# New stage orders for four engines in the pipelined first part of a four-layer graph network

## The diff under test

The twelve tables of the fill, the turn and the drain hold the same pairs in another order. No stage, wait, buffer or instruction is added or removed. The tables of the tail (TAIL_*) are only wrapped in other lines. In the diff the four tables of the turn are whole, those of the fill and two of the drain are cut, and DRAIN_DVE and DRAIN_POOL, reordered in the same manner, are left out.

```diff
@@ -352,150 +352,153 @@
         BATCH_STAGES = ("scores", "transpose", "attend", "aggregate", "mix", "probs_high", "sums_out", "exp",
                         "max", "probs_low", "attention_scale", "attention_out")
         TURN_PE = (
-            ("attend", 1), ("neighbours", -3), ("aggregate", -5), ("scores", 4), ("scores", 5), ("transpose", 3),
-            ("attend", 2), ("queries", 2), ("scores", 6), ("keys", 2), ("aggregate", -4), ("attend", 3),
-            ("transpose", 4), ("mix", -5), ("scores", 7), ("aggregate", -3), ("hidden", -3), ("aggregate", -2),
-            ("transpose", 5), ("mix", -4), ("attend", 4), ("mix", -3), ("mix", -2), ("values", 2), ("transpose", 6))
+            ("attend", 1), ("neighbours", -3), ("scores", 4), ("transpose", 3), ("queries", 2), ("attend", 2),
+            ("aggregate", -5), ("scores", 5), ("scores", 6), ("keys", 2), ("attend", 3), ("transpose", 4),
+            ("aggregate", -4), ("mix", -5), ("hidden", -3), ("aggregate", -3), ("attend", 4), ("mix", -4),
+            ("transpose", 5), ("aggregate", -2), ("scores", 7), ("mix", -3), ("values", 2), ("transpose", 6),
+            ("mix", -2))
         TURN_ACT = (
-            ("v_first", 1), ("probs_high", 2), ("exp", 3), ("v_second", 1), ("agg_high", -3), ("x1_high_0", -1),
-            ("x1_high_1", -1), ("probs_high", 3), ("sums_out", -5), ("exp", 4), ("q_high", 2), ("k_high", 2),
-            ("q_full", 2), ("sums_out", -4), ("probs_high", 4), ("exp", 5), ("sums_out", -3), ("exp", 6),
-            ("hidden_out_0", -3), ("probs_high", 5), ("sums_out", -2), ("hidden_out_1", -3), ("x2_apply", -2))
+            ("v_first", 1), ("probs_high", 2), ("exp", 3), ("v_second", 1), ("x1_high_0", -1), ("agg_high", -3),
+            ("x1_high_1", -1), ("probs_high", 3), ("exp", 4), ("sums_out", -5), ("q_high", 2), ("k_high", 2),
+            ("q_full", 2), ("probs_high", 4), ("sums_out", -4), ("exp", 5), ("exp", 6), ("sums_out", -3),
+            ("hidden_out_0", -3), ("hidden_out_1", -3), ("probs_high", 5), ("sums_out", -2), ("x2_apply", -2))
         TURN_DVE = (
             ("max", 0), ("agg_low", -4), ("attention_scale", -2), ("probs_low", -1), ("attention_out", -2),
-            ("max", 1), ("attention_scale", -1), ("attention_out", -1), ("k_low", 1), ("second_sum", -3), ("max", 2),
-            ("probs_low", 0), ("x2_stats", -3), ("x2_moments", -3), ("x1_stats", -1), ("attention_scale", 0),
-            ("probs_low", 1), ("hidden_stats_0", -4), ("x1_moments", -1), ("attention_out", 0), ("max", 3),
-            ("v_left", 1), ("probs_low", 2), ("attention_scale", 1), ("hidden_stats_1", -5), ("attention_out", 1))
+            ("max", 1), ("hidden_stats_1", -5), ("attention_scale", -1), ("k_low", 1), ("max", 2),
+            ("attention_out", -1), ("probs_low", 0), ("second_sum", -3), ("x2_stats", -3), ("x2_moments", -3),
+            ("x1_stats", -1), ("attention_scale", 0), ("x1_moments", -1), ("probs_low", 1), ("max", 3),
+            ("attention_out", 0), ("hidden_stats_0", -4), ("v_left", 1), ("probs_low", 2), ("attention_scale", 1),
+            ("attention_out", 1))
         TURN_POOL = (
-            ("x1_low_0", -2), ("x1_low_1", -2), ("xt_high", 2), ("x1_biased", -3), ("q_low", 1), ("first_sum", -1),
-            ("xt_low", 2), ("x2_rstd", -3), ("x1_rstd", -1), ("x1_apply", -1), ("v_third", 1))
+            ("x1_low_0", -2), ("x1_biased", -3), ("q_low", 1), ("first_sum", -1), ("x1_low_1", -2), ("x2_rstd", -3),
+            ("xt_high", 2), ("x1_rstd", -1), ("xt_low", 2), ("x1_apply", -1), ("v_third", 1))
 
         FILLED, DRAINED = 5, G - 2
 
         FILL_PE = (
             ("keys", 0), ("queries", 0), ("scores", 0), ("values", 0), ("scores", 1), ("keys", 1), ("queries", 1),
-            ("transpose", 0), ("scores", 2), ("scores", 3), ("values", 1), ("attend", 0), ("transpose", 1),
...
-            ("transpose", 21), ("mix", 12), ("attend", 20), ("mix", 13), ("mix", 14), ("values", 6),
-            ("transpose", 22))
+            ("transpose", 0), ("scores", 2), ("values", 1), ("scores", 3), ("attend", 0), ("transpose", 1),
+            ("anorm_t", 0), ("queries", 2), ("transpose", 2), ("keys", 2), ("attend", 1), ("transpose", 3),
...
         FILL_ACT = (
-            ("k_high", 0), ("q_high", 0), ("weights_high", 0), ("v_first", 0), ("exp", 0), ("q_high", 1),
-            ("q_full", 1), ("k_high", 1), ("probs_high", 0), ("v_second", 0), ("exp", 1), ("exp", 2),
...
-            ("sums_out", 14), ("hidden_out_1", 1), ("x2_apply", 2))
+            ("weights_high", 0), ("k_high", 0), ("q_high", 0), ("v_first", 0), ("exp", 0), ("v_second", 0),
+            ("q_high", 1), ("k_high", 1), ("q_full", 1), ("probs_high", 0), ("exp", 1), ("v_first", 1), ("exp", 2),
+            ("probs_high", 1), ("q_full", 2), ("probs_high", 2), ("exp", 3), ("q_high", 2), ("v_second", 1),
...
         FILL_DVE = (
-            ("clear_keys", 0), ("mask", 0), ("q_low", 0), ("max", 0), ("weights_low", 0), ("v_left", 0),
-            ("degrees", 0), ("max", 1), ("k_low", 1), ("max", 2), ("probs_low", 0), ("attention_scale", 0),
-            ("attention_out", 0), ("scale_adjacency", 0), ("probs_low", 1), ("v_left", 1), ("max", 3), ("anorm_t", 0),
...
-            ("attention_scale", 17), ("hidden_stats_0", 0), ("probs_low", 18), ("attention_out", 17))
+            ("clear_keys", 0), ("weights_low", 0), ("mask", 0), ("q_low", 0), ("max", 0), ("v_left", 0),
+            ("degrees", 0), ("max", 1), ("scale_adjacency", 0), ("max", 2), ("probs_low", 0), ("k_low", 1),
+            ("v_left", 1), ("attention_scale", 0), ("probs_low", 1), ("attention_out", 0), ("max", 3),
+            ("anorm_t", 0), ("probs_low", 2), ("attention_scale", 1), ("attention_out", 1), ("attention_scale", 2),
...
         FILL_POOL = (
-            ("xt_high", 1), ("xt_low", 1), ("split_adjacency", 0), ("q_low", 1), ("v_third", 0), ("degree_power", 0),
-            ("xt_high", 2), ("xt_low", 2), ("q_low", 2), ("late_split", 0), ("v_third", 1), ("xt_high", 3),
...
+            ("xt_high", 1), ("split_adjacency", 0), ("xt_low", 1), ("degree_power", 0), ("v_third", 0), ("q_low", 1),
+            ("xt_high", 2), ("xt_low", 2), ("late_split", 0), ("q_low", 2), ("xt_high", 3), ("v_third", 1),
+            ("xt_low", 3), ("first_sum", 0), ("x1_rstd", 0), ("x1_apply", 0), ("v_third", 2), ("x1_low_0", 0),
...
         DRAIN_PE = (
-            ("attend", 57), ("neighbours", 11), ("aggregate", 51), ("scores", 60), ("scores", 61), ("attend", 58),
-            ("transpose", 59), ("mix", 51), ("aggregate", 52), ("scores", 62), ("transpose", 60), ("aggregate", 53),
-            ("attend", 59), ("mix", 52), ("hidden", 11), ("aggregate", 54), ("mix", 53), ("transpose", 61),
-            ("attend", 60), ("aggregate", 55), ("mix", 54), ("scores", 63), ("transpose", 62), ("attend", 61),
...
-            ("neighbours", 15), ("hidden", 14), ("neighbours", 16), ("hidden", 15), ("hidden", 16))
+            ("attend", 57), ("scores", 60), ("aggregate", 51), ("scores", 61), ("transpose", 59), ("attend", 58),
+            ("mix", 51), ("aggregate", 52), ("scores", 62), ("attend", 59), ("transpose", 60), ("aggregate", 53),
+            ("scores", 63), ("neighbours", 11), ("mix", 52), ("aggregate", 54), ("mix", 53), ("transpose", 61),
+            ("attend", 60), ("hidden", 11), ("aggregate", 55), ("transpose", 62), ("attend", 61), ("mix", 54),
...
         DRAIN_ACT = (
-            ("v_first", 15), ("probs_high", 58), ("exp", 59), ("agg_high", 11), ("v_second", 15), ("sums_out", 51),
-            ("x1_high_0", 13), ("probs_high", 59), ("exp", 60), ("sums_out", 52), ("x1_high_1", 13), ("sums_out", 53),
...
```

More of the change, by code:

```diff
@@ L377, in build @@
             ("keys", 0), ("queries", 0), ("scores", 0), ("values", 0), ("scores", 1), ("keys", 1), ("queries", 1),
-            ("transpose", 0), ("scores", 2), ("scores", 3), ("values", 1), ("attend", 0), ("transpose", 1),
-            ("anorm_t", 0), ("attend", 1), ("transpose", 2), ("queries", 2), ("keys", 2), ("transpose", 3),
-            ("attend", 2), ("scores", 4), ("scores", 5), ("values", 2), ("scores", 6), ("scores", 7), ("attend", 3),
-            ("transpose", 4), ("transpose", 5), ("attend", 4), ("keys", 3), ("row_bias", 0), ("transpose", 6),
@@ L397, in build @@
-            ("transpose", 22))
-        FILL_ACT = (
-            ("k_high", 0), ("q_high", 0), ("weights_high", 0), ("v_first", 0), ("exp", 0), ("q_high", 1),
-            ("q_full", 1), ("k_high", 1), ("probs_high", 0), ("v_second", 0), ("exp", 1), ("exp", 2),
[L401 to L416, removed]
-            ("sums_out", 14), ("hidden_out_1", 1), ("x2_apply", 2))
@@ L440, in build @@
-        FILL_POOL = (
-            ("xt_high", 1), ("xt_low", 1), ("split_adjacency", 0), ("q_low", 1), ("v_third", 0), ("degree_power", 0),
-            ("xt_high", 2), ("xt_low", 2), ("q_low", 2), ("late_split", 0), ("v_third", 1), ("xt_high", 3),
```

(138 more changed lines are left out.)

17 lines of the change are left out of this document (removed), and 79 rows, old and new, of tables (DRAIN_ACT, DRAIN_DVE, DRAIN_POOL, FILL_POOL).

## The computation

```python
# x: 64 graphs of 128 nodes x 128 features; adj: 128 x 128, shared by all graphs
def _L0_gnn_ref(h, W, adj):                      # masked attention, 4 heads of 32
    qkv = h @ W
    ...
    mask = jnp.where(adj == 0, -jnp.inf, 0.0)
    scores = jnp.einsum('bhid,bhjd->bhij', q, k) / np.sqrt(HEAD_DIM) + mask
    attn = jax.nn.softmax(scores, axis=-1)
    out = jnp.einsum('bhij,bhjd->bhid', attn, v)
    ...
def _L1_gnn_ref(x, W, adj, bias):                # diagonal, upper, lower part of adj
    h = jnp.einsum('bjf,kfo->kbjo', x, W)
    out = einsum(adj_0, h[0]) + einsum(adj_1, h[1]) + einsum(adj_2, h[2])
    return out + bias[None, None, :]
def _L2_gnn_ref(features, A, W1, b1, g1, be1, W2, b2, g2, be2):
    ...                                          # A_hat = normalised adjacency
    agg = jnp.einsum('nm,bmd->bnd', A_hat, features)
    x = agg.reshape(-1, d)
    h = jax.nn.relu(_batchnorm(x @ W1.T + b1, g1, be1))   # mean, var over all 8192 rows
    out = h @ W2.T + b2
    out = _batchnorm(out, g2, be2)
    ...
def _L3_gnn_ref(x, adj, ...):                    # two graph layers, then LSTMs over windows of 1 to 4
    ...
x = _layernorm(x + _L0_gnn_ref(x, L0_gnn_W, adj), axis=-1)
x = _layernorm(x + _L1_gnn_ref(x, L1_gnn_W, adj, L1_gnn_bias), axis=-1)
x = _layernorm(x + _L2_gnn_ref(x, adj, ...), axis=-1)
x = _layernorm(x + _L3_gnn_ref(x, adj, ...), axis=-1)
```

## The kernel as it stood

| | |
|---|---|
| median of 3 runs | 366.23 us (364.86 to 366.44) |
| span of the profiled execution, slowest core | 362.6 us (8 cores: 361.1 to 362.6) |
| own time of the profiled execution | not recorded apart from its span; the timed runs are 2.3 to 3.8 us longer than the span |
| TensorE matmul busy | 345.6 us, 95% |
| ScalarE busy | 304.3 us, 84% |
| VectorE busy | 294.4 us, 81% |
| GpSimd busy | 232.3 us, 64% |

### Its profile

How to read it: one execution, slowest core, us unless ns; L and a number is a source line. 1 busy time by engine, 2 the same in 40 slices (tenths; PEclk the granted TensorE clock), 3 DMA queues, 4 the chain that set the end, 5 groups by cost and what they waited for, 6 DMA issues and landing times. The chain is left out here.

```text
span 362.6 us, 9487 instructions; the slowest of 8 cores (361.1 to 362.6 us)
## 1 busy us (share of the span) xinstructions
PE 345.6 (95%) x2813; PEld 291.6 (80%) x2813; DVE 294.4 (81%) x1417; ACT 304.3 (84%) x762; POOL 232.3 (64%) x368
## 2 busy tenths in 40 slices
PE   8998899999999999999999999999999998999994
PEld 3765698898998998989999899888764447679994
DVE  6779899899999998999999999987675436447766
ACT  2778799899999999999999999996779955578774
POOL 7347898988889787898888987789610003700232
PEclk9999999999999999999999999999999999999997
DMA  3369665353563634637436354300007000000001
GB/s 94 80 159 219 186 166 136 79 127 89 118 157 100 155 88 118 156 87 167 108 99 163 96 125 103 73 2 4 1 2 231 0 0 2 0 3 1 0 2 58
DMA packets 19300, 32.22 MB, mean 89 GB/s; under 512 B 4017, under 2 KB 5426, under 8 KB 19122
## 3 DMA queue, kind: packets, MB, share of 16 engines
q1 hardware_dynamic: 19106, 31.43, 35.2%
q10 hardware_dynamic: 144, 0.20, 0.2%
HBM read 11.43 MB, written 0.52 MB: 33 GB/s over the span
## 5 line engine op out<-in xcount | busy, mean ns | idle before, releaser
L1484 ACT ACTIVATE work_a<-work_a 128x128 f32<-128x128 f32 x256 | 82.2, 409 | 0.9 <-DVE work_a L1649 0.8
L1649 DVE CUSTOM_DVE_ANT_0 work_a<-bank,mask 128x128 f32<-128x128 f32 x256 | 58.9, 286 | 0.6 <-issue 0.4
L1258 PE MATMUL bank<-w_l,work_a 128*128 128x128 f32 x384 | 52.2, 279 | 0.7 <-ACT work_a L1445 0.7
L1258 PEld LDWEIGHTS bank<-w_l,work_a 128*128 128x128 f32 x384 | 47.1, 191 | 1.1 <-ACT work_a L1445 0.8
L1571 DVE SCALAR_TENSOR_TENSOR probs_lo<-bank,probs_hi 128x512 f16<-128x512 f32 x64 | 43.6, 682 | 0.5 <-ACT probs_hi L1439 0.4
L1439 ACT ACTIVATE probs_hi<-bank 128x512 f16<-128x512 f32 x64 | 38.7, 605 | 2.9 <-PE bank L1267 2.8
L1267 PE MATMUL bank<-ident,work_a 128*128 128x128 f32 x256 | 39.1, 275 | 1.5 <-DVE probs_lo L1571 1.5
L1343 PE MATMUL bank<-k_head,q_pairs 128*128 128x256 f32 x240 | 38.1, 290 | 2.0 <-issue 1.8
L1343 PEld LDWEIGHTS bank<-k_head,q_pairs 128*128 128x128 f32 x240 | 32.8, 189 | 4.1 <-issue 2.6
L1445 ACT COPY work_a<-bank 128x384 f32<-128x384 f32 x64 | 31.2, 488 | 5.8 <-PE bank L1231 3.1
L1750 POOL TENSOR_TENSOR work_a<-work_a,neg_half_wide 128x4 f32<-128x4 f32 (+1 forms) x34 | 33.2, 977 | 2.7
(11 more groups left out here) (204 smaller groups left out, 1015.6 us busy)
## 6 DMA issues: line engine op xcount, KB each, us to landing
q_pairs<-q_parts SPq DMA_DIRECT2D x60, 128.0 KB, 2.3
k_head<-k_parts SPq DMA_DIRECT2D x60, 128.0 KB, 2.4
work_a<-in_xt SPq DMA_DIRECT2D x16, 256.0 KB, 3.8
work_a<-in_x SPq DMA_DIRECT2D x16, 256.0 KB, 4.0
k_head<-k_parts SPq DMA_DIRECT2D x60, 64.0 KB, 2.0
lstm_w<-in_lstm_w SPq DMA_DIRECT2D x1, 2048.0 KB, 10.3
out<-fin SPq DMA_DIRECT2D x2, 192.0 KB, 2.1
wqkv<-in_wqkv ACTq DMA_DIRECT2D x1, 192.0 KB, 3.6
```

The lines of the kernel that those rows point to most:

```text
L1258: mm = pe.matmul(z_bank(y)[:, b * D:(b + 1) * D], agg3[:, b % 2, k * N:(k + 1) * N], w_l1[:, k, :], start=(k == 0), stop=(k == 2))
L1484: e = act.activation(scores[:, b % 2, cols], scores[:, b % 2, cols], ACT.Exp, bias=neg_max[:, b % 2, h:h + 1], scale=-1.0)
L1649: op = dve.tensor_tensor_reduce(scores[:, b % 2, cols], (S0, S1)[b % 2][:, cols], mask[:], -1.0, 3.0e38, ALU.add, ALU.min, neg_max[:, b % ...
```

## Measured

Change in run time: +2.1%.

The changed kernel takes 373.38 us (373.28 to 373.49), the kernel before 365.94 us (364.86 to 366.44) in the same comparison: ratio 1.0207, 95% interval 1.0187 to 1.0228. It is 7.4 us slower; 363.2 us were forecast.

What follows compares the result with a forecast made beforehand. The prediction took three nearly full engines, with ScalarE's 4.3 us idle time, to bound the loop's gain to about 4 us. Its terms, -2.7 - 1.0 - 0.3 + 1.0 = -3.0 us, turned 366.2 into 363.2 us, range 359.0 to 367.5.

Steps and rivals of the forecast that it cites:

- Bounds of the gain: Loop: three engines nearly full, work per turn unchanged; ScalarE's 4.3 us of idle time limits the gain to about 4 us.
- x2_rstd earlier, 0.3 us a turn gained: Loop, GpSimd: x2_rstd ahead of xt_high and xt_low halves x2_apply's 0.66 us wait on ScalarE; 2.7 us in nine turns.
- New waits, 1.0 us: Loop, TensorE: fewer stages between a turn's last transpose and the next turn's first; 1.0 us lost.
- the way to a slower kernel: Loop: the shorter TensorE stretch idles it 0.4 us in nine turns, nothing gained elsewhere; +3.6 us, 369.8 us; chance of slower 0.22.
- Fill, 1.0 us: Fill, 20 to 40 us, TensorE idle 2.96 us: weights_high and weights_low first, scores less bunched; 1.0 us gained.
- drain, 0.3 us gained: Drain, 240 to 255 us: TensorE idles 0.99 us, of which 0.3 us was credited as gained.

## Afterwards

### Why the prediction was wrong

**Main cause.** The forecast was 3 us faster; the kernel became 7.4 us slower, because the new orders close a circle of waits that comes round once a turn and is longer than the work of any engine. x2_moments on VectorE releases x2_rstd on GpSimd; there xt_high, x1_rstd, xt_low and x1_apply follow (6.7 us); ScalarE's x1_high_0 waits for x1_apply and agg_high stands behind it (0.9 us); VectorE's agg_low waits for agg_high, and the rest of the turn down to the next x2_moments stands behind agg_low (8.1 us). The three parts are cut from one way round, 105.33 to 121.09 us, so their sum of 15.76 us is no test by itself; seven turns in a row in the trace of the changed kernel take 15.74 to 15.77 us each, against 15.03 us on average before. The test is a run: with agg_high alone put back ahead of x1_high_0 in the changed kernel the turn was 15.18 us and the time 368.18 us instead of 373.38, 5.2 of the 7.4 us.

The first table of the Trainium skill's page "TensorE: Matmul & The Clock Gate" states that the queues of ScalarE, VectorE and GpSimd are strict FIFO; by that rule agg_high cannot pass x1_high_0 even when its input is there, and the trace agrees: agg_high started at 112.40 us, directly behind an x1_high_0 that had kept ScalarE idle 0.64 us.

**Bounds of the gain: beside the point.** The forecast read rightly that three engines were nearly full in the loop (134.05, 130.74 and 128.06 of 135 us) and bounded the gain by ScalarE's idle time, some 4 us. No run was faster than the kernel before, so the bound was not tested, and it says nothing about a loss. Full engines also mean that little slack is left: the turn had 15.03 us, and a circle of 15.76 us is enough to hold all four.

**x2_rstd earlier, 0.3 us a turn gained: the step that failed.** The forecast saw ScalarE's x2_apply stand 0.66 us for GpSimd's x2_rstd and took half of it as gained, 2.7 us in nine turns, once x2_rstd no longer stood behind xt_low. But x2_rstd was not held back by its queue. In the kernel before (L1861 xt_low, L1565 x2_moments, L1756 the first part of x2_rstd):

```profile
117.38 1.28 POOL L1861 TENSOR_TENSOR xt_lo<-work_a,xt_hi 128x512 fp32r<-128x512 f32 x1
...
118.31 0.28 DVE L1565 BATCH_NORM_AGGREGATE work_a<-work_a 128x2 f32<-128x6 f32 x3
...
118.75 0.19 POOL L1756 TENSOR_SCALAR work_a<-work_a 128x4 f32<-128x4 f32 x1
```

VectorE's x2_moments ended at 118.59 us, 0.16 us before x2_rstd started. In the changed kernel GpSimd comes to x2_rstd (L1758 there) early and waits:

```profile
121.09 0.19 POOL L1758 TENSOR_SCALAR work_a<-work_a 128x4 f32<-128x4 f32 x1 [0.63 <-DVE work_a L1567]
```

There too it starts 0.17 us behind x2_moments; in eight turns of either kernel it is 0.16 or 0.17 us. So x2_rstd already came as early as its input allowed, and the move had nothing to win. What it did was to add a cost. Moving x2_rstd ahead of xt_high and xt_low also moves these two (0.55 and 1.2 us) between x2_rstd and x1_apply, and the forecast did not price what waits behind x1_apply. The wait of x2_apply was 3.6 us in nine waits before and 4.4 us in eight after: it grew. With GpSimd's turn alone put back in the changed kernel the waits of x1_high_0 and agg_low were gone and the turn fell to 15.40 us, but the time was 374.31 us; by its trace the old GpSimd order does not fit the new TensorE order and the new fill.

**The swap on ScalarE: not looked at.** x1_high_0 ahead of agg_high is two words in the diff, and the forecast has no term for it. By itself it is nearly harmless: in the kernel before, alone, it gave 366.00 us, ratio 1.0018 (1.0001 to 1.0036), as x1_apply was done in time there. In the runs at hand it costs much only where GpSimd's chain ends late. Terms that are added one by one cannot show that.

**New waits, 1.0 us, and the way to a slower kernel: too small, and on the wrong engine.** The forecast put both on the shorter stretch between TensorE's last transpose of a turn and the next turn's first: 1.0 us in the sum, 3.6 us (369.8 us) at worst. The loss was 7.4 us, and it sat on GpSimd, ScalarE and VectorE. With TensorE's turn alone put back the changed kernel took 380.80 us, 7.4 us more. The kernel before with its own TensorE order, but with the ScalarE swap, the new GpSimd turn and hidden_stats_1 moved forward on VectorE, took 381.46 us. TensorE's new order is not the cause; among the other new orders it lessens the damage.

**Fill, 1.0 us, and drain, 0.3 us gained: not there.** v_first of group 6 started at 92.42 us before and 92.95 us after. With the new turns but the fill and drain of before the kernel took 373.61 us (372.33 to 374.30), the whole change 373.38 us. A gain of 1.3 us is not seen, though that spread cannot exclude a smaller one.

**What stays open.** The 2.2 us that are left with agg_high put back are partly in the turn (15.18 against 15.03 us, 1.2 us in eight) and otherwise in the last turn and the drain; no run isolates them. That hidden_stats_1 (0.6 us), moved between agg_low and x2_moments, lengthens the circle by its own duration is read from the chain and was not tried alone. The longer circles of the runs with 380.80 and 381.46 us, which include TensorE, are read from waits and timelines only.

### What to carry to other kernels

Where engines walk fixed tables of stages, a new order is judged by its circles: start at an item that waits, follow its releaser, then the queue back to the item before it that waited, until the same stage of another turn comes; the sum of the durations is a lower bound of the turn. In every queue look for an item whose input is early behind one whose input is late, above all where a slow chain of another engine ends in the late one. And put one such pair back before giving up the whole new order, or before mixing old and new tables: here one pair gave back 5.2 us, while TensorE's whole table put back made the kernel 7.4 us slower still, and GpSimd's made it no faster (374.31 against 373.38 us). Before crediting an item that is moved forward, look when its input comes: here the item already started 0.16 us behind its input, and moving it won nothing.
